# ScalarE copies the high parts of K and Q out of PSUM, and joins tanhs and exps of several units

## The edit

ScalarE copies the high parts of all K and Q jobs, except K of chunk 1 of the first pair, after the tanhs of the group that it has in hand and before its exps; VectorE waits for that copy and only subtracts. In rounds with a K or Q job VectorE adds all three units ahead of the take, where the group does not begin on a diagonal. ScalarE does the tanhs of the first two full units of a group in one instruction, all tanhs of a group before its exps, and the exps of three full units in one instruction. In the first pair two jobs change places.

```diff
-                  (7, "Q", 0, 0), (8, "WoT", 0, 0)]
+                  (7, "WoT", 0, 0), (8, "Q", 0, 0)]
...
-    SCALAR_HIGH = [i for i, e in enumerate(FIRST_JOBS) if e[1:3] in (("K", 3), ("Q", 3), ("K", 2))]
+    SCALAR_HIGH = [i for i, e in enumerate(FIRST_JOBS) if e[1] in "KQ" and (e[1], e[2]) != ("K", 1)]
...
+            def high(i, jobs, base, pair, first=False):
+
+                _, kind, c, _ = jobs[i]
                 cols = slice(CH * c, CH * (c + 1))
-                act.wait_ge(side_done, i + 1)
-                act.copy(T[:, HIGH, cols], side(i, True)).then_inc(high_copied, 1)
+                act.wait_ge(side_done, base + i + 1)
+                if not first:
+                    last_use = first_unit[c] + G if kind == "K" else last_unit[c] + 1
+                    act.wait_ge(scored, (pair - 1) * UNITS + last_use)
+                act.copy((K1 if kind == "K" else Qs)[:, HIGH, cols], side(i, first)).then_inc(high_copied, 1)
...
-            def clamp(pair, u, fresh=False):
+            def clamp(pair, u, n, fresh=False):
 
                 off = UNITS_OF[u][2]
-                act.wait_ge(scored, pair * UNITS + u + 1)
+                act.wait_ge(scored, pair * UNITS + u + n)
                 if not (fresh and u < CBUF):
-                    act.wait_ge(exp_done, pair * UNITS + u + 1 - CBUF)
-                act.activation(clamped[:, u % CBUF, :, off:CH], S(u % G)[:, :, off:CH], ACT.Tanh,
-                               scale=SCALE / SOFTCLAMP).then_inc(clamp_done, 1)
+                    act.wait_ge(exp_done, pair * UNITS + u + n - CBUF)
+                banks = psum[:, 2 * (u % G):2 * (u % G + n), :].rearrange("p (n a) q -> p n a q", a=2)
+                act.activation(clamped[:, u % CBUF:u % CBUF + n, :, off:CH], banks[:, :, :, off:CH], ACT.Tanh,
+                               scale=SCALE / SOFTCLAMP).then_inc(clamp_done, n)
...
+            def runs(g):
+
+                wide = [UNITS_OF[u][2] == 0 for u in range(G * g, G * (g + 1))]
+                if wide[0] and wide[1]:
+                    return ((0, 3),) if wide[2] else ((0, 2), (2, 1))
+                return (0, 1), (1, 1), (2, 1)
+
+            def group(pair, g, between=None, fresh=False):
                 u = G * g
-                clamp(pair, u, fresh)
-                clamp(pair, u + 1, fresh)
-                if UNITS_OF[u][2] == UNITS_OF[u + 1][2]:
-                    exps(pair, u, 2, fresh)
-                    clamp(pair, u + 2, fresh)
+                if runs(g)[0][1] > 1:
+                    clamp(pair, u, 2, fresh)
                 else:
-                    exps(pair, u, 1, fresh)
-                    clamp(pair, u + 2, fresh)
-                    exps(pair, u + 1, 1, fresh)
-                exps(pair, u + 2, 1, fresh)
+                    clamp(pair, u, 1, fresh)
+                    clamp(pair, u + 1, 1, fresh)
+                clamp(pair, u + 2, 1, fresh)
+                if between is not None:
+                    between()
+                for k, n in runs(g):
+                    exps(pair, u + k, n, fresh)
+
+            def round_of(pair, g, jobs, base, first=False):
+
+                def high_part_of():
+                    for i, e in enumerate(jobs):
+                        if e[0] == 2 * g and e[1] in "KQ":
+                            high(i, jobs, base, pair + 1, first)
+
+                if not first:
+                    save_o(pair, g)
+                if g + 1 < GROUPS or jobs is not LAST_JOBS:
+                    group(pair + (g + 1) // GROUPS, (g + 1) % GROUPS, high_part_of, first)
...
-            def split(bank, c, T, chain, copied=None):
+            def low(bank, c, T, copied):
 
                 cols = slice(CH * c, CH * (c + 1))
-                if copied is not None:
+                if copied is None:
+                    step(dve.tensor_copy(T[:, HIGH, cols], bank))
+                else:
                     dve.wait_ge(high_copied, copied)
-                else:
-                    dve.tensor_copy(T[:, HIGH, cols], bank).then_inc(vchain, 1)
-                    dve.wait_ge(vchain, chain + 1)
                 return dve.tensor_tensor(T[:, LOW, cols], bank, T[:, HIGH, cols].bitcast(F32), ALU.subtract)
...
                 diagonal = G * g % UNITS in diag_rank
+                halved = any(e[0] == 2 * g and e[1] in "KQ" for e in jobs)
                 add_unit(G * g)
                 if not diagonal:
                     add_unit(G * g + 1)
+                    if halved:
+                        add_unit(G * g + 2)
...
-                add_unit(G * g + 2)
+                if diagonal or not halved:
+                    add_unit(G * g + 2)
                 takes_at(2 * g + 1)
```

More of the change, by code:

```diff
@@ L90, in bass_macaron_block @@
     ORDER = list(reversed(range(CHUNKS)))
-    CHAIN = {"K": 1, "Q": 1, "den": 2}
+    CHAIN = {"den": 2}
     HIGH, LOW = 0, 1
@@ L94, in bass_macaron_block @@
     PRODUCTS = ((LOW, HIGH), (HIGH, HIGH), (HIGH, LOW))
-    SCALAR_HIGH = [i for i, e in enumerate(FIRST_JOBS) if e[1:3] in (("K", 3), ("Q", 3), ("K", 2))]
+    SCALAR_HIGH = [i for i, e in enumerate(FIRST_JOBS) if e[1] in "KQ" and (e[1], e[2]) != ("K", 1)]
+    BODY_HIGH = [i for i, e in enumerate(JOBS) if e[1] in "KQ"]
+    NH = len(BODY_HIGH)
     NJ, NFJ, NLJ = len(JOBS), len(FIRST_JOBS), len(LAST_JOBS)
@@ L103, in chain_before, with high_count @@
     def chain_before(jobs, i):
-        return sum(CHAIN.get(e[1], 0) for n, e in enumerate(jobs[:i]) if jobs is not FIRST_JOBS or n not in SCALAR_HIGH)
+        return sum(CHAIN.get(e[1], 0) for e in jobs[:i])
+    def high_count(jobs, i, base):
+        if jobs is FIRST_JOBS:
+            return SCALAR_HIGH.index(i) + 1 if i in SCALAR_HIGH else None
+        return base + BODY_HIGH.index(i) + 1
     NC, NFC = chain_before(JOBS, NJ), chain_before(FIRST_JOBS, NFJ)
@@ L625, in normalise_xa, with first_high @@
                 ins.then_inc(xa_ready, 1)
-            def first_high(k):
-                i = SCALAR_HIGH[k]
-                T, c = (K1 if FIRST_JOBS[i][1] == "K" else Qs), FIRST_JOBS[i][2]
+            def high(i, jobs, base, pair, first=False):
+                _, kind, c, _ = jobs[i]
                 cols = slice(CH * c, CH * (c + 1))
-                act.wait_ge(side_done, i + 1)
-                act.copy(T[:, HIGH, cols], side(i, True)).then_inc(high_copied, 1)
+                act.wait_ge(side_done, base + i + 1)
[3 more added lines that the diff above has]
+                act.copy((K1 if kind == "K" else Qs)[:, HIGH, cols], side(i, first)).then_inc(high_copied, 1)
+            def first_high(i):
+                high(i, FIRST_JOBS, 0, 0, True)
             roots(2, 1, tiles_of(0))
@@ L641, in _ @@
             roots(5, 1, tiles_of(3))
-            first_high(0)
+            first_high(SCALAR_HIGH[0])
             normalise_xa(3)
-            first_high(1)
-            first_high(2)
-            def clamp(pair, u, fresh=False):
+            first_high(SCALAR_HIGH[1])
+            first_high(SCALAR_HIGH[2])
+            def clamp(pair, u, n, fresh=False):
                 off = UNITS_OF[u][2]
-                act.wait_ge(scored, pair * UNITS + u + 1)
+                act.wait_ge(scored, pair * UNITS + u + n)
                 if not (fresh and u < CBUF):
-                    act.wait_ge(exp_done, pair * UNITS + u + 1 - CBUF)
-                act.activation(clamped[:, u % CBUF, :, off:CH], S(u % G)[:, :, off:CH], ACT.Tanh,
-                               scale=SCALE / SOFTCLAMP).then_inc(clamp_done, 1)
+                    act.wait_ge(exp_done, pair * UNITS + u + n - CBUF)
+                banks = psum[:, 2 * (u % G):2 * (u % G + n), :].rearrange("p (n a) q -> p n a q", a=2)
+                act.activation(clamped[:, u % CBUF:u % CBUF + n, :, off:CH], banks[:, :, :, off:CH], ACT.Tanh,
+                               scale=SCALE / SOFTCLAMP).then_inc(clamp_done, n)
             def exps(pair, u, n, fresh=False):
@@ L669, in exps @@
                                ACT.Exp, scale=SOFTCLAMP).then_inc(exp_done, n)
-            def group(pair, g, fresh=False):
-                u = G * g
-                clamp(pair, u, fresh)
-                clamp(pair, u + 1, fresh)
-                if UNITS_OF[u][2] == UNITS_OF[u + 1][2]:
-                    exps(pair, u, 2, fresh)
-                    clamp(pair, u + 2, fresh)
-                else:
-                    exps(pair, u, 1, fresh)
-                    clamp(pair, u + 2, fresh)
-                    exps(pair, u + 1, 1, fresh)
-                exps(pair, u + 2, 1, fresh)
+            def runs(g):
[4 more added lines that the diff above has]
+            def group(pair, g, between=None, fresh=False):
+                u = G * g
+                if runs(g)[0][1] > 1:
+                    clamp(pair, u, 2, fresh)
+                else:
+                    clamp(pair, u, 1, fresh)
[14 more added lines that the diff above has]
+                    group(pair + (g + 1) // GROUPS, (g + 1) % GROUPS, high_part_of, first)
```

(34 more changed lines are left out.)

## The program it belongs to

```python
q, k, v = (heads(x @ W.T) for W in (Wq, Wk, Wv))       # 16 heads of 64
sim = einsum('bhid,bhjd->bhij', q, k) * DH ** -0.5
sim = 50.0 * tanh(sim / 50.0)
sim = where(causal, sim, finfo.min)
out = einsum('bhij,bhjd->bhid', softmax(sim), v)
return out.reshape(b, n, 1024) @ Wo.T
x = x + 0.5 * ffn(layernorm(x)); x = x + attention(layernorm(x)); x = x + 0.5 * ffn(layernorm(x))
```

## Baseline

| | |
|---|---|
| time, median of 3 runs | 750.9 us (750.58 to 752.06) |
| the profiled execution | 751.5 us, span 749.7 us |
| TensorE busy | 690.1 us, 92% |
| ScalarE busy | 613.9 us, 82% |
| VectorE busy | 577.4 us, 77% |
| GpSimd busy | 248.8 us, 33% |
| tanh, L654 | 288 instructions, 269.1 us, mean 970 ns |
| exp, L668 | 200 instructions, 272.4 us |
| copy of a high part, L938, Q alone | 31 instructions, 21.4 us, mean 690 ns |

### One profiled run, no edit

How to read it: one execution, slowest core, us unless ns; L and a number is a source line. 1 busy time by engine, 2 the same in 40 slices (tenths; PEclk the granted TensorE clock), 3 DMA queues, 4 the chain that set the end, 5 groups by cost and what they waited for, 6 DMA issues and landing times.

```text
span 749.7 us, 13816 instructions
## 1 busy us (share of the span) xinstructions
PE 690.1 (92%) x4554; PEld 357.6 (48%) x4554; DVE 577.4 (77%) x847; ACT 613.9 (82%) x653; POOL 248.8 (33%) x175
## 2 busy tenths in 40 slices
PE   2977999999999999999999999999999999998786
PEld 1644545545454445444544455454544444454354
DVE  5357777797869777888689777978797879878853
ACT  3858998888878988888888988898789888899564
POOL 3421132514243313422352326142434134234142
PEclk9998999999999999999999999999999999999889
DMA  3000000000000000000000000000000000000001
GB/s 98 0 12 1 1 5 12 1 1 5 10 0 0 3 8 2 0 0 3 10 0 0 3 10 0 0 3 10 0 0 3 0 0 0 0 1 1 0 1 56
DMA packets 9524, 4.98 MB, mean 7 GB/s; under 512 B 672, under 2 KB 9376, under 8 KB 9504
## 3 DMA queue, kind: packets, MB, share of 16 engines
q1 hardware_dynamic: 8832, 4.20, 2.0%
q10 hardware_dynamic: 672, 0.52, 0.2%
HBM read 3.67 MB, written 1.05 MB: 6 GB/s over the span
## 4 chain that ended last, share of the span: by engine, by line
PE 36%; issue 22%; DVE 14%; POOL 8%; ACT 6%; ACTq 0%; DVEq 0%; POOLq 0%
PE psum L451 12%; PE psum L473 11%; DVE psums L1015 6%; ACT clamped L654 5%; POOL psums L786 5%; PE psum L434 3%; PE psum L404 3%; POOL probs L779 3%; PE psum L429 2%; PE psum L342 1%; DVE K L940 1%; DVE K L938 1%; ACT probs L668 1%; DVE rden L988 1%; DVE den_t L980 1%
## 5 line engine op out<-in xcount | busy, mean ns | idle before, releaser
L654 ACT ACTIVATE clamped<-psum 128x1024 f32<-128x1024 f32 (+1 forms) x288 | 269.1, 970 | 57.4 <-PE psum L451 56.8
L668 ACT ACTIVATE probs<-clamped 128x2048 f32<-128x2048 f32 (+2 forms) x200 | 272.4, 1367 | 26.1 <-ACT clamped L654 18.7
L1015 DVE TENSOR_TENSOR psums<-psums,probs 128x1024 f32<-128x1024 f32 (+3 forms) x240 | 255.0, 1062 | 15.9 <-POOL psums L786 10.7
L473 PE MATMUL psum<-probs,V 128*64 128x512 f32 (+3 forms) x1280 | 250.7, 529 | 0.1
L786 POOL TENSOR_TENSOR psums<-psums,probs 128x1024 f32<-128x1024 f32 x48 | 114.1, 2378 | 361.1 <-DVE psums L1015 361.1
L451 PE MATMUL psum<-Qs,K 64*128 64x512 f32 (+3 forms) x1920 | 220.0, 372 | 0.0
L451 PEld LDWEIGHTS psum<-Qs,K 64*128 64x128 f32 x1920 | 161.0, 185 | 67.3 <-issue 35.5
L473 PEld LDWEIGHTS psum<-probs,V 128*64 128x64 f32 x1280 | 89.0, 137 | 152.6 <-issue 147.2
L779 POOL TENSOR_TENSOR probs<-probs,causal 128x256 f32<-128x256 f32 (+1 forms) x96 | 104.9, 1113 | 65.2 <-ACT probs L668 64.1
L404 PE MATMUL psum<-xaT,WT 128*64 128x512 f32 x256 | 69.7, 624 | 6.0 <-DVE WT L967 5.0
L1013 DVE COPY psums<-probs 128x1024 f32<-128x1024 f32 x32 | 39.8, 1243 | 14.2 <-POOL probs L779 13.2
(11 more groups left out here) (101 smaller groups left out, 441.4 us busy)
## 6 DMA issues: line engine op xcount, KB each, us to landing
X<-in_L_attn_x_dram SPq DMA_DIRECT2D x4, 256.0 KB, 5.5
out_dram<-X SPq DMA_DIRECT2D x4, 256.0 KB, 2.4
raw_qkv<-in_L_attn_Wq_dram SPq DMA_DIRECT2D x8, 64.0 KB, 1.8
raw_qkv<-in_L_attn_Wk_dram SPq DMA_DIRECT2D x8, 64.0 KB, 2.0
raw_qkv<-in_L_attn_Wv_dram SPq DMA_DIRECT2D x8, 64.0 KB, 1.9
raw_o<-in_L_attn_Wo_dram SPq DMA_DIRECT2D x8, 64.0 KB, 1.9
w_up_nat<-in_L_ffn_w_up_dram ACTq DMA_DIRECT2D x1, 256.0 KB, 4.2
w_dn_nat<-in_L_ffn_w_down_dram ACTq DMA_DIRECT2D x1, 256.0 KB, 5.1
```

The lines of the kernel that those rows point to most:

```text
L473: last = pe.matmul(o, V[:, jt, DH * a:DH * (a + 1)], probs[:, u % PBUF, a, col:col + width], start=first, stop=last_one)
L654: act.activation(clamped[:, u % CBUF, :, off:CH], S(u % G)[:, :, off:CH], ACT.Tanh, scale=SCALE / SOFTCLAMP).then_inc(clamp_done, 1)
L668: act.activation(probs[:, u % PBUF:u % PBUF + n, :, off:CH], clamped[:, u % CBUF:u % CBUF + n, :, off:CH], ACT.Exp, scale=SOFTCLAMP).then_ ...
L1015: dve.tensor_tensor(total, total, new, ALU.add).then_inc(summed, 1)
```

## Measured

Change in run time: +0.61%.

The changed kernel takes 755.25 us (median of 5 runs, 754.81 to 756.12) against 750.83 us before, a ratio of 1.0061 with a 95% interval of 1.0049 to 1.0072: slower by 4.4 us. The profiled execution has a span of 753.9 us, against 749.7 before.

A forecast was written before the change was run, and what follows sets the result against it. The prediction took TensorE to bound the kernel in the eight head pairs, busy for 92% of the span. From 750.9 us it took 10 us gained and added 3.5 us given back: 744.4 us, predicted as 744, range 736 to 752.

The forecast's parts named there:

- two waits of TensorE for VectorE: Before out of chunks 2 and 1, VectorE losing the copy gives up to 0.72 us each, 1.44 us per pair.
- five other jobs become marginal: K and Q takes after all three tanhs end about when TensorE wants the bank; 0.1 us each, 3.5 us given back.
- ScalarE's balance is even: Per pair ScalarE takes on eight copies, 4.6 us, and regains about as much from some twenty merges; not on the path.
- The strongest way to the slow side: ScalarE, later by its copies, holds seven jobs by 0.5 us each, 3.5 us per pair; about 765 us; slower: 0.15.

## Review

### Why the prediction was wrong

The prediction was 744 us, in a range of 736 to 752, with 74% for faster; measured were 755.25 against 750.83 us.

The main cause is the order of VectorE's queue. In rounds with a K or Q job the change put the addition of a group's third unit, 1.22 us, ahead of the take of the side bank. Taking the copy off VectorE freed 0.7 us there, so the take came about 0.5 us later, and it had no room: in one round before the change the take ended at 405.95 us and TensorE used the bank at 406.08, and the same 0.13 us lie between the two (409.05 and 409.18) in the changed kernel, where TensorE does wait. TensorE waits 0.55, 0.60 and 0.49 us in three jobs of a pair, 1.64 us, against 1.32 us gained. With nothing but that addition put back behind the take, the kernel took 742.58 us against 750.22 before, a ratio of 0.9892 (0.9867 to 0.9916), a pair took 77.70 us instead of 79.60, and the three waits were gone. With nothing but the addition moved ahead in the kernel before, it took 772.91 us, and the same three jobs waited 1.25, 1.32 and 0.71 us.

Point by point:

- That two waits of TensorE for VectorE shrink by up to 0.72 us each, 10 us in seven pairs: right in its cause, and near in the sum, but that in part by luck. They fell by 0.39 and 0.93 us, 1.32 us a pair or 9.2 us in seven. The first was only 0.39 us long and could not give 0.72 (the two make 1.82 us in a pair, not the 2.2 read from a stretch of 260 us). The second fell by 0.2 us more than the length of the copy; 0.12 us of that is TensorE getting there later, 8.78 us after the start of its den job instead of 8.66, and the rest was not traced.
- That five other jobs become marginal because the take now waits for ScalarE, priced at 0.1 us each or 3.5 us: the step that failed. The path through ScalarE was sized well: the end of the subtraction was put at 3.5 us behind the last score and TensorE's return to the bank at 3.6 us. With the addition out of the way VectorE waited 0.58 us for ScalarE's copy; from the start of the job, which follows the last score, to the end of the take it was 3.48 us (398.18 to 401.66), and TensorE went on after 3.61 us (at 401.79) with no wait in the profile. But the take has a second path, VectorE's own queue, and the sum left out the addition of 1.22 us that the diff puts into it. Three jobs of a pair waited for that, and the term was 1.64 × 7 = 11.5 us, not 3.5. With this term, the 9.2 us gained and the 1.8 us of the start (below) the sum is 750.8 - 9.2 + 11.5 + 1.8 = 754.9 us, beside 755.25 measured. (By the trace a pair grew by 0.24 us, not by the 0.32 of these waits, and 0.5 us came behind the loop.)
- That ScalarE's balance is even: right. It is busy 68.5 us in one pair now, and before the change it was 68.0.
- Nothing was allowed for the start, which lost 1.8 us between TensorE's first scores and the first round of the loop. The first joint tanh waits for two scored units, and the load of ScalarE's table, 1.28 us, now stands behind that wait, so TensorE's second group of scores waits 1.02 us for its banks. With the first group in the former order the start was as short as before, 44.69 us against 46.53, and the kernel took 752.21 us beside 750.22. With only the load moved ahead of the wait it was 45.25, so the load is 1.28 us of the loss and the later joint tanh about 0.5. The Trainium skill, "ScalarE: Activation LUTs", "What ACT_TABLE_LOAD costs", puts a load at about 1283 ns and adds a drain of about 1380 ns. The trace agrees on the load, 1.28 us. The drain is not seen here: with the load moved ahead of the wait, ScalarE's copy ahead of it ended at 65.82 us, the load ran from 65.84 to 67.12, and the next instruction began at 67.13.
- The strongest way to the slow side was named as ScalarE coming late by its copies. The sign came about by another engine. That ScalarE can do this was shown only where the exp was left between the tanhs: with ScalarE's copies, but its tanhs and exps and VectorE's additions in the order of before, the kernel took 816.00 us against 751.50, and seven jobs of a pair waited 0.84 to 2.31 us behind a take of K or Q.

The joined instructions gained nothing by themselves: alone in the kernel before they gave 755.11 us against 750.22. In the change they came with the order, all tanhs and then the copy and then the exps, that lets ScalarE's copy come in time. Whether that order needs the joining was not tried.

### What to carry to other kernels

When a pass moves from one engine to another, write down both queues ahead of the hand-over, in order, with the length of every instruction that now stands in front of it; a reorder in the same diff can take back more than the move frees. The time from the end of the hand-over to the use that waits for it is not all room: here it was 0.13 us, and the same 0.13 us where TensorE waited. With no room an instruction put ahead is paid in full: the addition of 1.22 us cost 1.25 us where nothing had been freed, and 0.55 us where a copy of 0.69 us had gone. Where the first instruction of a function is given a later wait, see whether the table load goes behind that wait too.

### What the runs showed of the hardware

In the run with ScalarE's copies alone TensorE waited 2.31 us ahead of the out job of chunk 1, and the scores behind it took 3.76 us. The windows view over that stretch and TensorE's timeline:

```profile
341.06:345.00 3.94, 3.94 (x20) 2.58 (x22) 3.84 (x6) 1.61 (x3) 0.00 (x0) 0.70 0.00 0
```

```profile
341.06 1.08 PE L444 MATMUL psum<-OT,WoT 128*64 128x512 f32 x4 [2.31 <-DVE K L972]
342.07 3.76 PE L461 MATMUL psum<-Qs,K 64*128 64x512 f32 x18
```

The granted clock is 0.70 on average there, so part of the stretch ran at the lower of the two levels (1.2 instead of 2.4 GHz). Six of the seven waits of 2.3 us at this place were followed by such slow scores, 3.41 to 3.92 us. Behind the seventh, no shorter, they took 2.34 us, and the windows view shows a clock of 1.00:

```profile
429.43 1.08 PE L444 MATMUL psum<-OT,WoT 128*64 128x512 f32 x4 [2.30 <-DVE K L972]
430.43 2.34 PE L461 MATMUL psum<-Qs,K 64*128 64x512 f32 x18
```

The pair that begins there took 86.84 us (429.43 to 516.27), the one before it 88.37 (341.06 to 429.43). So the fall of the clock cost about 1.5 us beyond the wait itself, and the length of the wait alone does not say whether it comes. The wait of 1.43 us at the same place in the kernel before was followed by 2.3 us for the same scores, at a clock of 1.00. With 7.3 us more of waits in a pair than before, the 1.5 us are most of what is left of the 9.0 us by which the pair of 88.37 us is longer.
